# Attention 0's products in pairs on strips of TensorE's array, and C products of the first state-space layer on GpSimd

### Which function is being tuned?

```python
# attention 0: batch 4 x 256 tokens, 8 query heads, 2 key heads of size 32, window 64
scores = einsum('bhqd,bhkd->bhqk', q, k) / sqrt(32) + mask
scores = tanh(scores / 30) * 30
out = einsum('bhqk,bhkd->bhqd', softmax(scores), v)
# state space: 256 channels, 16 states, 256 tokens, 4 batches
def step(state, inp):
    d, b, c, u = inp
    dA = exp(d[..., None] * A)
    state = state * dA + (d * u)[..., None] * b[:, None, :]
    y = einsum('bdn,bn->bd', state, c)
```

### What was edited?

For half steps 4 to 26 the B product is written to two banks of PSUM instead of to `hS`, the scan reads it there and writes `hS`, and GpSimd makes the C product in place, once the scan of its half step and the B product of the next are done. The two banks are taken from attention 0: its scores have two banks instead of four, so that the scores of a unit wait for the tanh of the unit before. The products of the two heads of a unit are written in turn, scores on two strips of 32 rows of the array into two banks, values with 64 columns of V each into two halves of the partitions of one bank. The values' copy is 128 x 256 instead of 33 x 512, and two transposes of 128 x 128 replace four of 33 columns.

```diff
@@ -51,6 +51,7 @@
 STEPS = 2 * 2 * DS
+POOL_STEPS = range(4, 27)
 PAIR_STEPS = DS
@@ -176,7 +177,7 @@
         rden0 = sb("rden0", [P, 4])
-        O0 = tabs[0:D0 + 1, :, :, :].rearrange("p a b c -> p (a b c)")[:, 0:2 * S]
+        O0 = tabs.rearrange("p a b c -> p (a b c)")[:, 0:S]
         aT0 = hT
@@ -380,8 +382,19 @@
-            pool.wait_ge(s["rope0_done"], 1)
-            gp.memset(V0[:, :, D0:D0 + 1], 1.0).then_inc(s["pt0_fill"], 1)
+            def times_c(g):
+
+                pool.wait_ge(s["scan_done"], g + 1)
+                pool.wait_ge(s["dbu_ready"], g + 2)
+                pool.wait_ge(ld_bc[g % SB_LOADS], 16 * (g // SB_LOADS + 1))
+                h = ring(hS, g)
+                gp.tensor_tensor(h, h, BCb[g % SB_LOADS][:, 1:2, :].broadcast_to([P, DT, HALF]), ALU.mult).then_inc(s["c_ready"], 1)
+
+            for g in POOL_STEPS:
+                if g == 6:
+                    pool.wait_ge(s["rope0_done"], 1)
+                    gp.memset(V0[:, :, D0:D0 + 1], 1.0).then_inc(s["pt0_fill"], 1)
+                times_c(g)
             ln_rstd(1)
@@ -593,23 +606,22 @@
                     act.wait_ge(s["delta_ready"], 2)
-                sc.copy(dst, ps[:, 2 + i % 4, :]).then_inc(s["tr0_copied"], 1)
+                sc.copy(dst, ps[:, i % 4, :]).then_inc(s["tr0_copied"], 1)
             def a_tr_copy(hf):
                 act.wait_ge(s["a_tr_mm"], 2 * hf + 1)
-                sc.copy(aT0[:, 0, 512 * hf:512 * hf + 512], ps[:, 4, :]).then_inc(s["a_tr_act"], 1)
+                sc.copy(aT0[:, 0, 512 * hf:512 * hf + 512], ps[:, 2, :]).then_inc(s["a_tr_act"], 1)
...
                     act.wait_ge(s["pv0_tr"], u)
-                sc.copy(O0, ps[0:D0 + 1, 4, :]).then_inc(s["pv0_copied"], 1)
+                sc.copy(O0, ps[:, 2, 0:S]).then_inc(s["pv0_copied"], 1)
...
                     act.wait_ge(s["s0_exp"], 2 * (u - 1))
-                sb0 = 2 * (u % 2)
-                sc.activation(TH0[u % 2], ps[:, sb0:sb0 + 2, 0:W0 + P], ACT.Tanh, scale=SCORE0).then_inc(s["s0_tanh"], 1)
+                sc.activation(TH0[u % 2], ps[:, 0:2, 0:W0 + P], ACT.Tanh, scale=SCORE0).then_inc(s["s0_tanh"], 1)
                 act.wait_ge(s["s0_tanh"], u + 1)
@@ -879,6 +891,9 @@
+            def dbu(g):
+                return ps[:, DBU_BANK:DBU_BANK + 2, :] if g in POOL_STEPS else ring(hS, g)
+
             def ssm_dbu(g):
@@ -888,7 +903,10 @@
                 b = BCb[g % SB_LOADS][:, 0:1, :].broadcast_to([P, DT, HALF])
-                v.tensor_tensor(ring(hS, g), DU[:, :, pair(pr)], b, ALU.mult).then_inc(s["dbu_ready"], 1)
+                if g in POOL_STEPS:
+                    dve.wait_ge(s["scan_done"], g)
+                    dve.wait_ge(s["qkv0_copied"], NT)
+                v.tensor_tensor(dbu(g), DU[:, :, pair(pr)], b, ALU.mult).then_inc(s["dbu_ready"], 1)
@@ -896,8 +914,12 @@
                 dve.wait_ge(s["da_ready"], DT * (g + 1))
-                v.tensor_tensor_scan(f(h), f(a), f(h), 0.0, ALU.mult, ALU.add).then_inc(s["scan_done"], 1)
+                v.tensor_tensor_scan(f(h), f(a), f(dbu(g)), 0.0, ALU.mult, ALU.add).then_inc(s["scan_done"], 1)
+                if g in POOL_STEPS:
+                    return
                 dve.wait_ge(s["scan_done"], g + 1)
+                if g == POOL_STEPS.stop:
+                    dve.wait_ge(s["c_ready"], g)
                 c = BCb[g % SB_LOADS][:, 1:2, :].broadcast_to([P, DT, HALF])
@@ -1009,18 +1031,18 @@
                     dve.wait_ge(s["at0_ready"], u)
-                o = ps[:, 5, 0:4 * (D0 + 1)].rearrange("p (h d) -> p h d", d=D0 + 1)
-                v.reciprocal(rden0[:], o[:, :, D0 * (1 - g)]).then_inc(s["at0_den"], 1)
+                o = ps[:, 3, 0:S].rearrange("p (h d) -> p h d", d=2 * D0)
+                v.reciprocal(rden0[:], o[:, :, D0 - g]).then_inc(s["at0_den"], 1)
                 dve.wait_ge(s["at0_den"], u + 1)
...
                 v.tensor_tensor(H[:, 2 * b:2 * b + 2, c:c + 2 * D0].rearrange("p t (r d) -> p t r d", d=D0),
-                                o[:, :, g:g + D0].rearrange("p (t r) d -> p t r d", t=2),
+                                o[:, :, D0 * g:D0 * g + D0].rearrange("p (t r) d -> p t r d", t=2),
                                 rden0[:].rearrange("p (t r) -> p t r", t=2).unsqueeze(3).broadcast_to([P, 2, 2, D0]),
...
                 dve.wait_ge(s["a_tr_mm"], 2 * hf + 2)
-                v.tensor_copy(aT0[:, 1, 512 * hf:512 * hf + 512], ps[:, 5, :]).then_inc(s["a_tr_dve"], 1)
+                v.tensor_copy(aT0[:, 1, 512 * hf:512 * hf + 512], ps[:, 3, :]).then_inc(s["a_tr_dve"], 1)
@@ -1287,6 +1309,8 @@
                 pe.wait_ge(ld["ctx"], 16)
+                if l:
+                    pe.wait_ge(s["scan_done"], POOL_STEPS.stop)
                 for d in tiles:
@@ -1387,16 +1411,19 @@
                 pe.wait_ge(s["tr0_copied"], 8)
-                if u >= 2:
-                    pe.wait_ge(s["s0_tanh"], u - 1)
+                if u:
+                    pe.wait_ge(s["s0_tanh"], u)
                 q0 = S * b
+                bank = lambda i: i
+                rows = lambda i: slice(D0 * (2 * rp + i), D0 * (2 * rp + i) + D0)
                 for i in range(2):
-                    r, k = 2 * rp + i, 2 * (u % 2) + i
-                    rows = slice(D0 * r, D0 * r + D0)
-                    mm(ps[:, k, 0:W0 + P], identb[:], mask0[:], start=True, stop=True, skip_group_check=True)
-                    mm(ps[:, k, 0:W0], kT0[rows, g, q0:q0 + P], qT0[rows, g, q0:q0 + W0], start=False, stop=True, skip_group_check=True)
-                    last = mm(ps[:, k, W0:W0 + P], kT0[rows, g, q0 + P:q0 + S], qT0[rows, g, q0 + P:q0 + S], start=False, stop=True,
-                              skip_group_check=True)
+                    mm(ps[:, bank(i), 0:W0 + P], identb[:], mask0[:], start=True, stop=True, skip_group_check=True)
+                for i in range(2):
+                    mm(ps[:, bank(i), 0:W0], kT0[rows(i), g, q0:q0 + P], qT0[rows(i), g, q0:q0 + W0], start=False, stop=True,
+                       skip_group_check=True)
+                for i in range(2):
+                    last = mm(ps[:, bank(i), W0:W0 + P], kT0[rows(i), g, q0 + P:q0 + S], qT0[rows(i), g, q0 + P:q0 + S], start=False,
+                              stop=True, skip_group_check=True)
                 last.then_inc(s["s0_mm"], 1)
@@ -1407,8 +1434,9 @@
                 for kb_ in range(2):
-                    last = mm(ps[0:D0 + 1, 4, :], V0[:, 2 * b + kb_, D0 * g:D0 * g + D0 + 1], PT0[u % 2][:, :, kb_, :],
-                              start=(kb_ == 0), stop=(kb_ == 1))
+                    for r in range(2):
+                        last = mm(ps[2 * D0 * r:2 * D0 * r + 2 * D0, 2, 0:S], V0[:, 2 * b + kb_, g:g + 2 * D0], PT0[u % 2][:, r, kb_, :],
+                                  start=(kb_ == 0), stop=(kb_ == 1))
                 last.then_inc(s["pv0_mm"], 1)
@@ -1417,9 +1445,7 @@
                 for t in range(2):
-                    for r in range(2):
-                        c = (2 * t + r) * (D0 + 1)
-                        last = tr(ps[:, 5, c:c + D0 + 1], O0[:, S * r + P * t:S * r + P * t + P], ident[0:D0 + 1, 0:D0 + 1])
+                    last = tr(ps[:, 3, P * t:P * t + P], O0[:, P * t:P * t + P], ident[:])
                 last.then_inc(s["pv0_tr"], 1)
```

More of the change, by code:

```diff
@@ L272, in build @@
         CONV_BANK = [0, 4]
+        DBU_BANK = 4
         ACC_BANK = 6
@@ L1381, in _ @@
                         src = K40[:, 4 * hf + t, g, :]
-                    last = tr(ps[:, 2 + i % 4, P * t:P * t + P], src, ident[:])
+                    last = tr(ps[:, i % 4, P * t:P * t + P], src, ident[:])
                 last.then_inc(s["tr0_mm"], 1)
@@ L1429, in a_tr @@
                     for t in range(4):
-                        last = tr(ps[:, 4 + c, P * t:P * t + P], H[:, 4 * hf + t, P * c:P * c + P], ident[:])
+                        last = tr(ps[:, 2 + c, P * t:P * t + P], H[:, 4 * hf + t, P * c:P * c + P], ident[:])
                     last.then_inc(s["a_tr_mm"], 1)
```

### What does the profiler show before the change?

One profiled execution on the slowest core, in us unless ns is written; L12 is line 12 of the kernel. 1 busy time (PEld: TensorE's weight loads), 2 busy tenths in 40 slices (PEclk: granted clock), 3 DMA queues, 4 the chain that ended last, 5 costly groups with the idle time before them and its releaser, 6 DMA issues.

```text
span 958.3 us, 11879 instructions
## 1 busy us (share of the span) xinstructions
PE 796.9 (83%) x3952; PEld 568.9 (59%) x3952; DVE 722.7 (75%) x1090; ACT 477.6 (50%) x990; POOL 213.0 (22%) x155
## 2 busy tenths in 40 slices
PE   6652679897599996889988879889883799999997
PEld 2331445555333563566666656656772489999996
DVE  4879999899966986899899789869928744444443
ACT  1743546560326302667667556656762445444442
POOL 1000000001230022111101111201003357666663
PEclk9785779899899999899999999999995899999999
DMA  4314122224120112011110111111100044344331
GB/s 163 115 45 162 63 109 92 89 107 158 76 94 0 67 45 88 22 46 44 44 62 28 44 47 43 44 45 57 55 1 0 1 160 163 131 136 158 133 131 44
DMA packets 24208, 74.60 MB, mean 78 GB/s; under 512 B 3120, under 2 KB 5696, under 8 KB 23776
## 3 DMA queue, kind: packets, MB, share of 16 engines
q1 hardware_dynamic: 23776, 71.51, 21.2%
q10 hardware_dynamic: 384, 2.49, 0.8%
HBM read 72.55 MB, written 1.44 MB: 77 GB/s over the span
## 4 chain that ended last, share of the span: by engine, by line
PE 48%; DVE 25%; ACT 12%; issue 11%; POOL 2%; DMA 0%; POOLq 0%; DVEq 0%; ACTq 0%; SPq 0%
DVE hS L899 8%; PE ps L1535 7%; PE ps L1649 6%; PE ps L1650 6%; PE ps L1651 6%; DVE hS L891 4%; PE ps L1496 3%; PE ps L1614 3%; ACT dA L531 3%; PE ps L1515 2%; PE ps L1602 2%; PE ps L1300 2%; PE ps L1292 1%; PE ps L1593 1%; DVE lnst L917 1%
## 5 line engine op out<-in xcount | busy, mean ns | idle before, releaser
L899 DVE TENSOR_TENSOR_SCAN hS<-dA,hS 128x1024 f32<-128x1024 f32 x64 | 146.5, 2288 | 23.6 <-ACT dA L531 22.5
L1273 DVE SCALAR_TENSOR_TENSOR arena<-ps,arena 128x1024 f32<-128x1024 f32 x32 | 39.2, 1225 | 102.1 <-ACT arena L771 93.0
L1300 PE MATMUL ps<-ident,hS 128*128 128x128 f32 x512 | 71.5, 289 | 38.0 <-DVE hS L902 37.9
L1300 PEld LDWEIGHTS ps<-ident,hS 128*128 128x128 f32 x512 | 61.0, 148 | 65.5 <-DVE hS L902 44.7
L1535 PE MATMUL ps<-WB,hT 128*128 128x512 f32 x192 | 88.9, 608 | 3.8 <-DVE arena L1148 2.0
L531 ACT ACTIVATE dA<-DEL,negA 128x510 f32<-128x510 f32 x128 | 84.9, 719 | 5.4 <-DVE hS L899 5.0
L420 POOL TENSOR_TENSOR MHl<-arena,MHh 128x1024 fp32r<-128x1024 f32 x34 | 81.7, 2404 | 16.7 <-ACT MHh L774 16.7
L1649 PE MATMUL ps<-Wh,MHh 128*128 128x256 f32 x272 | 77.9, 287 | 6.0 <-POOL MHl L420 6.0
L902 DVE TENSOR_TENSOR hS<-hS,BCb 128x1024 f32<-128x1024 f32 x64 | 78.4, 1225 | 2.2
L891 DVE TENSOR_TENSOR hS<-DU,BCb 128x1024 f32<-128x1024 f32 x64 | 77.8, 1216 | 0.1
L1650 PE MATMUL ps<-Wl,MHh 128*128 128x256 f32 x272 | 77.7, 285 | 0.0
(11 more groups left out here) (220 smaller groups left out, 1864.7 us busy)
## 6 DMA issues: line engine op xcount, KB each, us to landing
BCb<-bc_dram SPq DMA_DIRECT2D x64, 512.0 KB, 3.7
arena<-gate_dram SPq DMA_DIRECT2D x32, 512.0 KB, 3.7
WB<-in_we SPq DMA_DIRECT2D x34, 256.0 KB, 2.7
WB<-in_wqkv SPq DMA_DIRECT2D x1, 3072.0 KB, 12.7
WA<-in_wo ACTq DMA_DIRECT2D x1, 2048.0 KB, 7.6
WA<-in_ffn SPq DMA_DIRECT2D x1, 1408.0 KB, 8.0
pkb<-in_pk SPq DMA_DIRECT2D x2, 698.0 KB, 4.7
X<-in_x SPq DMA_DIRECT2D x1, 1024.0 KB, 7.6
```

Source lines behind the costliest of these rows:

```text
L899: v.tensor_tensor_scan(f(h), f(a), f(h), 0.0, ALU.mult, ALU.add).then_inc(s["scan_done"], 1)
L1300: last = mm(ps[:, ACC_BANK + j // 2, 256 * (j % 2) + P * d:256 * (j % 2) + P * d + P], src[:, d, P * j:P * j + P], ident[:], start=(first ...
```

### What were the times without the change?

| | |
|---|---|
| median of the runs | 961.93 us |
| profiled execution, its own time | 960.09 us |
| span of its trace | 958.3 us |
| TensorE busy | 796.9 us (83%) |
| VectorE busy | 722.7 us (75%) |
| ScalarE busy | 477.6 us (50%) |
| GpSimd busy | 213.0 us (22%) |
| chain that ended last, by engine | PE 48%, DVE 25%, ACT 12%, issue 11%, POOL 2% |
| busy of 50 us in 100 to 150 us | PE 40.18, DVE 48.25, ACT 29.26, POOL 0.12 |
| busy of 50 us in 150 to 200 us | PE 47.36, DVE 44.77, ACT 29.59, POOL 0.00 |
| granted TensorE clock in the two | 0.77 and 0.93 of full speed |

### Did it help?

The kernel now needs 1.6% less time.

The changed kernel takes 947.4 us (median of 4 runs, 944.81 to 947.95) against 963.47 us before (median of 4, 960.11 to 965.09): ratio 0.9838, 95% interval 0.981 to 0.9867. The profiled execution took 946.95 us, its span is 945.2 us.

The account below looks back on a forecast made before the run. VectorE and TensorE were taken to bound the kernel together while attention 0's units run. 15 us beside the units plus 4.4 for half steps 8 to 11 minus 1.5 at the entry made 18 us: 944 us, range 935 to 960.

Parts of the forecast that it names:

- both engines as the bound: Beside attention 0's units: VectorE's half step of 5.14 us and TensorE's nearly as long work of a unit bound together.
- the way to the other side: Attention 0's units: strips don't overlap, TensorE still needs 5.2 us a unit; with the late entry about 965 us.
- How much the strips overlap: TensorE's products of a unit: eight passes in turn cost the time of five; the cycle becomes 4.1 to 4.2 us.
- The forecast's 4.0: TensorE's work of a unit: values 1.2 us, masks, scores and transposes 1.7, with the addition 4.0.
- The stretch from the scan of half step 12 to that of 27: Half steps beside attention 0's units: 1.0 us won for each of 15, 15 us.
- Half steps 8 to 11, without a unit: Half steps with no attention unit beside them: about 1.1 us won each, 4.4 us.
- The late entry: Where the rotation ends: transposes 4 to 5 us later, eating half steps 4 and 5's 2.4 us and 1.5 more.
- The late exit: From the scan of half step 27 to that of 28: the prediction had no term for a loss here.
- GpSimd's price: C products on GpSimd: about 2.4 us each, beside the next scan and division, not what bounds.
- The sum: Gain over the altered half steps: 15 + 4.4 - 1.5, 18 us.

### Why was the prediction right, and where its sizes were off?

**The main cause.** Beside attention 0's units, VectorE and TensorE each had 5.1 us of work in a half step, so each part of the change alone brings nothing there and both together bring 1.28 us a half step. (Strips are parts of TensorE's array, 32 rows for the scores and 64 columns for the values, one for each of a unit's two heads.) Shown by four runs: with the strips alone, all C products on VectorE, the half step stayed at 5.13 us (kernel 963.2 us, ratio to before 1.002); with GpSimd's part alone, no products in pairs, at 5.14 us (968.9 us, ratio 1.0049); with both it is 3.86 us (947.4 us, ratio 0.9838); before it was 5.14 us. With one kind of product overlapping it lies between: 4.26 us with the values, 4.29 us with the scores. The prediction had named both engines as the bound and held. It had also named the way to the other side, strips that don't overlap, at about 965 us; without any overlap the kernel was indeed slower than before.

**How much the strips overlap.** The prediction reckoned that eight passes on two strips take the time of five, since each product is issued as two passes of one strip, and so put TensorE's work at 4.0 us and the half step at 4.1 to 4.2 us. This step was mis-sized: for the values eight take the time of about four and a half (1.94 us on one strip, 1.08 on two). Masks and scores went from 1.95 to 1.1 us, and TensorE's work, from start to start, to about 3.4 us (masks and scores 1.1, transposes 0.4, values 1.0, addition 0.9). The forecast's 4.0 had 0.2 us too much in each of values, scores with transposes, and the addition, which it took at its busy time of 1.09 us though the next products start before it ends. Then VectorE sets the half step, 3.86 us: it is busy for 24.55 of the 25 us from 140 to 165 us, TensorE for 23.02 (B product 1.22, scan 2.29, the division's 0.16 and 0.29, a little overlapped). The stretch from the scan of half step 12 to that of 27 gave 19.8 us where 15 were forecast, 1.0 for each of 15 half steps. Thirteen of them gave 15.9 us together. The two in which TensorE also turns the first half of attention 0's output, behind which its clock is low, gave 3.8 us (7.88 and 7.47 us went to 5.74 and 5.77); the prediction had counted them like the others. The Trainium skill, "TensorE: Matmul & The Clock Gate", section "Part 3: Packing small matmuls — row/col tiling", states that products placed on different tiles of the array, a tile being given by the partitions at which operands and output begin, run concurrently. The trace agrees for the values' two column strips, 1.94 us on one against 1.08 on two.

**Half steps 8 to 11, without a unit**, gave 3.9 us, forecast 4.4. They went from 4.72 to 3.76 us each, not to 3.6: the B product now waits 0.20 us behind the scan, which reads the PSUM banks that it is to write.

**The late entry.** The prediction saw that the C product of half step 5 would wait on GpSimd for the B product of 6, and TensorE's addition of 5 would hold up the 32 transposes; it put the transposes 4 to 5 us behind the rotation and the net loss at 1.5 us. The mechanism was right, the sizes were 5.4 us and 2.2 us: from the scan of half step 3 to that of 8 it is 37.66 us where it was 35.50. (The scan of 8 begins 2.8 us later than before; 0.6 us of that was there before the first altered half step.) The addition itself took 1.97 us there, against 1.09 in the middle of the stage, behind 12.4 us in which TensorE had no product. With the addition of 5 moved behind the transposes the scan of half step 8 began 4.9 us earlier (111.72 against 116.65 us); 1.5 us of it were left at the scan of 27.

**The late exit** was missing in the prediction, which put it at nothing. GpSimd's last product runs beside a scan with both operands in SBUF, takes 4.34 us instead of 2.35, and holds VectorE's next C product for 2.25 us; from the scan of 27 to that of 28 the kernel lost 2.2 us.

**GpSimd's price.** The prediction took 2.4 us for a product and called it no bound. It took 2.35 us beside a scan with its B product in PSUM. But that holds only by the placement: with the B products in SBUF each took 4.34 us, the half step 5.56 us, the kernel 976.4 us, ratio 1.0153. The Trainium skill, "SBUF — State Buffer", section "SBUF: two separate sides", states that a GpSimd operation that reads SBUF and a VectorE operation with two SBUF inputs hold one pair of ports in turn, each for a whole instruction. The timings fit it: such a product began 0.1 us behind the scan and ended 2.15 us after it, near the 2.35 us that it takes beside a scan from PSUM.

**The sum.** 19.8 + 3.9 - 2.2 - 2.8 makes 18.7 us at the end of the stage, where 18 were forecast. That these two lie so close is luck: the stretch beside the units gave 4.8 us more than forecast, which paid for the entry, the exit and half steps 8 to 11. Medians differ by 16.1 us. In the trace 1.9 us go at the entry of the feed-forward part, where the granted clock was 0.63 and then 0.52; why it was low there stays open. Another 3.1 us go near 560 us, where the clock fell to 0.51 behind a thin stretch of TensorE's work (15.11 us from scan to scan became 18.17). An earlier end of attention 0 is not what brings that one: with the strips alone the place came 0.7 us later than before the change (570.77 against 570.03 us) and took 18.15 us all the same, and with the addition of 5 moved it came 20.0 us earlier and took 15.12. What does bring it stays open.

### What carries over to other kernels?

Where two engines have the same work in a loop, relieve both in one change and test each relief alone: here neither alone made the kernel faster, together they gave 1.6%. When work goes to GpSimd, look at what VectorE reads meanwhile: with one of its operands in PSUM the two ran side by side, with both in SBUF they took turns, and the gain became a loss. And look at the first and last step of such a loop: a product that waits for the next step's work carries that wait across whatever stands between them in the other engines' order.

### What was not expected of the hardware?

- Products on two column strips overlap even when four instructions of one strip are written ahead of four of the other: 1.09 us in that order, 1.08 in turn, 1.94 on a single strip. For scores on row strips a full-width mask product stood between the heads, and there was no overlap (1.95 us against 1.1); that the mask product is the reason was not tried.
- A scan takes 2286 ns with its second operand in PSUM and the same with both in SBUF, and a B product 1226 ns into PSUM and 1213 to 1216 into SBUF; what the placement changed was GpSimd's time, 4.34 to 2.35 us.
- In attention 1, in code that is the same before and after, two stretches alike (2.65 and 2.53 of 6 us busy) were followed by a granted clock of 1.00 in one trace and 0.51 in the other. From scan to scan that place took 15.11 us before the change, 18.17 in the changed kernel, 18.15 with the strips alone, 16.81 with the heads one after the other or the values on one strip, 15.12 with the addition of 5 moved and 15.11 with no pairs.
